# Six phases on one core: attention packing of four tiles and norms moved up, feed-forward weight loads split, weights of three phases loaded during the phase ahead

## The chip, the cores and the metric

The kernel runs on one core of a Trainium2 chip, in one launch. A core has five engines that run their own instruction streams: PE (matrix multiply, with PEld as its weight load), DVE (vector), ACT (scalar functions), POOL (general) and SP, which here does nothing but issue DMA transfers. They meet at semaphores. The metric is the device time of one execution, in microseconds.

## The reference

Four blocks follow each other, each added to its input and normalised over the 256 features (`D`), on 8 x 1024 tokens:

```python
x = L0_attn_h                       # (8, 1024, 256)
x = layernorm(x + attention(x))     # 16 heads of 16; q, k by exp map (sinh), softmax of the
                                    # Lorentz product: space_dot - q_time * k_time
x = layernorm(x + fp4_ffn(x))       # silu(gate) * up, then down, width 704
x = layernorm(x + mamba(x))         # in_proj, conv, selective scan, layernorm, gate, out_proj
x = layernorm(x + rwkv(x))          # sigmoid(xr Wr) * (relu(xk Wk)^2 Wv)
# in attention
log_map0(x) = arcsinh(|x|) / |x| * x          # exp_map0 with sinh, where |x| > 1e-7
q_time = sqrt(1 / curv + sum(q_hyp^2))
# in the feed-forward: x and every weight are quantised in blocks of 16
scale = max(max(abs(xb)) / 6, 1e-12); q = GRID[searchsorted(MID, abs(xb / scale))] * sign * scale
```

## The kernel before

Six phases run one after the other, each a `Phase` with its own SBUF, PSUM and semaphores. At its end a phase clears its semaphores and all engines meet at a barrier, so nothing of a phase begins before the whole of the one ahead is done. Intermediate results go through DRAM. In a phase, each engine's program is written out by hand in its own function (`projections`, `packing`, `step`, ...), and the order of those calls is the order on the engine.

**Attention** (`at`) takes 8 batches, 8 tiles of 128 tokens each. For one batch:

- *Projections*, t = 0 to 8: PE transposes the input (`at_hT`) and multiplies it into `at_ps_s`. DVE evacuates q and k (`at_qk`, L898) and v (`at_v`, L900) of tile t. ACT squares `at_qk` of tile t-1 (L651), and DVE sums the squares to `at_n` (L907).
- Work of the batch before is mixed in: ACT takes the deviations (`at_std`, L610) at t = 2, DVE their reciprocals at t = 3 (`scales`), and DVE normalises two tiles (`at_att`, L886) at each of t = 4 to 7 (`normed`).
- *Head series*: the sinh factors of four tiles at a time (`QUAD`), in two groups. `head_series` and `head_factors` are on DVE, `head_exps` (L616 to L619) and `head_times` (L624) on ACT; these two change ACT's function table, hence the rows ACT_TABLE_LOAD. Group 0 is worked out at t = 4 to 6 of the projections, group 1 at the start of the packing.
- *Packing*, t = 0 to 8: DVE multiplies q and k by their factors (`vectors`: `at_xv`, L850, L852). ACT rounds them to bf16 (`first_parts`: `at_part`, L631). DVE takes the rest (`rests`: `at_rest`, L869), ACT rounds that (L667), and both copy the parts into `at_pack`: DVE L859, L861 and L932 to L936, ACT L672 and L673. PE transposes the packs to `at_qkT`.
- *Heads*: scores, row maxima on DVE (L714), exponentials on ACT (L538), and the sum over v.

**Feed-forward** (`ff`) first quantises its weights on DVE in four lots: three of 4 x 256 columns from w_gate and w_up (`ff_wgu_raw`) and one of w_down (`ff_wd_raw`, 1408 columns). A lot is `divide` (L1015 to L1023), the magnitudes on ACT (L1027), `snap` (L1032, L1034) and `rescale` (L1039). PE turns the quantised weights, ACT copies them to `ff_wguT` and `ff_wdT` (L1274). All five loads count on one semaphore, and the first `divide` waits for all of them; SP issues them only after POOL has cleared the pads (`s_clear`). x follows in 16 pairs of tiles. For a pair p, `step` on PE makes gate and up of both halves (`gate_up`, L1206), ACT the silu (L1298), DVE the product `ff_hid` (L1372) and its quantisation (`ff_qh`), and PE in a later step the transposes and the product with w_down.

**Mamba input** (`si`), **scan** (`sc`), **Mamba output** (`so`) and **rwkv** (`rw`): `si`, `so` and `rw` begin on SP with their own weight loads (7, 5 and 5 of them) and then load x (`si_xb`, `so_xin` with `so_yin` and `so_uin`, `rw_xin`). PE turns the weights and then the first x.

The lines with which the first lot waits, and those with which SP starts feed-forward:

```python
sp.wait_ge(s_clear, 1)
...
dve.wait_ge(s_w, 5 * 16)
lots[0][0].divide(dve, lots[0][1]).then_inc(s_wn, 1)
```

Of the kernel before, what the change touches and what calls it, by code (L numbers as in the profile page):

```python
# [92 lines left out]
def attention_phase(nc, sh, ident, h, curv, wq, bq, wk, bk, wv, bv, wo, bo, x1):  # L93
# [34 lines left out]
    with Phase(nc, "at") as ph:  # L128
# [913 lines left out]
def fp4_phase(nc, sh, ident, x1, w_gate, w_up, w_down, x2):  # L1042
# [9 lines left out]
    with Phase(nc, "ff") as ph:  # L1052
# [33 lines left out]
        s_w = sem("weights_loaded")  # L1086
# [100 lines left out]
        def _(pe):  # L1187
            for n, (src, dst) in enumerate(turns):
                for lot in range(len(lots)):
                    if n == lot_turns[lot][0]:  # L1190
                        pe.wait_ge(s_wq, lot + 1)
                if n % 4 == 0 and n >= 16:
                    pe.wait_ge(s_wready, n - 12)
                rows, cols = dst.shape
# [1630 lines left out]
```

## Time and profile before

| | us |
|---|---|
| median of 3 runs | 5837.79 (5836.69 to 5843.51) |
| profiled execution | 5837.27, its span in the trace 5835.6 |
| mean granted TensorE clock | 0.807 of full speed |

| phase | from | us | PE busy | DVE busy | ACT busy | clock |
|---|---|---|---|---|---|---|
| attention | 0.00 | 2567.70 | 2251.07 | 1921.84 | 1568.43 | 0.93 |
| feed-forward | 2567.70 | 684.50 | 580.59 | 544.62 | 281.63 | 0.95 |
| Mamba input | 3252.20 | 594.50 | 279.39 | 524.09 | 435.05 | 0.69 |
| scan | 3846.70 | 1383.00 | 1213.22 | 1358.53 | 1162.87 | 0.50 |
| Mamba output | 5229.70 | 359.70 | 292.03 | 297.35 | 185.53 | 0.94 |
| rwkv | 5589.40 | 246.20 | 199.07 | 189.34 | 97.03 | 0.94 |

Busy is time in which an engine executes, so what is left of a phase is waiting. A clock of 1 is 2.4 GHz and 0.5 is 1.2 GHz, the two levels; a mean between them is a mixture. Over the span PE is busy 83%, DVE 83%, ACT 64%, POOL 19%.

### The profile page before, as it was taken

How to read it: one execution, taken by the hardware profiler on the slowest of the kernel's cores; microseconds unless marked ns; L12 is line 12 of the kernel's file. 1: busy time of each engine (PE TensorE's matmuls, PEld its weight loads, DVE VectorE, ACT ScalarE, POOL GpSimd, SP SyncE). 2: the span in 40 equal slices, each digit the busy share in tenths (PEclk: the TensorE clock that was granted, in tenths of full speed). 3: DMA queues.
4: the chain of work that ended last, by engine and by line, in shares of the span. 5: the costliest groups of instructions: out<-in, count | busy, mean ns of one | idle time of the engine just before them, and what ended most of it. 6: DMA issues, size and time to landing. Idle time of an engine off the chain costs nothing. (4 is left out here: it accounts for less than half of the span.)

```text
span 5835.6 us, 94542 instructions
## 1 busy us (share of the span) xinstructions
PE 4815.4 (83%) x27420; PEld 2055.4 (35%) x27420; DVE 4835.8 (83%) x10599; ACT 3730.5 (64%) x5401; POOL 1094.8 (19%) x1593
## 2 busy tenths in 40 slices
PE   6979798997979797968999645448888888878878
PEld 3333434343333434325666322201111111115555
DVE  6777786868687777758888599989999999988878
ACT  5656656666656565644444477768888888875534
POOL 0001010100000000101111000024444444435511
PEclk8989999998989898979999866655555555559999
DMA  0000000000000000001111244421111111125522
GB/s 26 1 8 9 9 8 9 9 1 16 1 16 1 16 1 8 1 26 36 43 40 40 67 141 148 137 89 49 48 50 51 51 48 51 51 68 178 174 80 72
DMA packets 198913, 273.64 MB, mean 47 GB/s; under 512 B 13989, under 2 KB 157989, under 8 KB 192454
## 3 DMA queue, kind: packets, MB, share of 16 engines
q1 hardware_dynamic: 181190, 252.90, 13.8%
q10 hardware_dynamic: 17408, 16.78, 0.8%
q8 instruction: 168, 2.75, 0.2%
q14 instruction: 147, 1.20, 0.1%
HBM read 151.14 MB, written 118.49 MB: 46 GB/s over the span
## 5 line engine op out<-in xcount | busy, mean ns | idle before, releaser
L714 DVE TENSOR_REDUCE at_nmax<-at_ps_t 128x1 f32<-128x512 f32 x2048 | 1337.9, 686 | 351.5 <-PE at_ps_t L366 338.4
L538 ACT ACTIVATE at_probsT<-at_ps_s 128x1024 f32<-128x1024 f32 x1024 | 992.3, 1021 | 621.6 <-PE at_ps_s L398 621.6
L366 PE MATMUL at_ps_t<-at_qkT 108*128 108x512 bf16 x2048 | 821.8, 403 | 38.5 <-DVE at_nmax L714 22.4
L2140 DVE SCALAR_TENSOR_TENSOR sc_decayed<-sc_da,sc_state 128x256 f32<-128x256 f32 x2048 | 775.6, 425 | 9.3 <-ACT sc_da L2095 8.3
L2102 ACT ACTIVATE sc_xd<-sc_ps_du,sc_bt 128x512 f32<-128x512 f32 x1024 | 650.8, 693 | 176.9 <-PE sc_ps_du L2043 176.9
L2150 DVE CUSTOM_DVE_ANT_0 sc_state<-sc_xd,sc_decayed 128x256 f32<-128x256 f32 x2048 | 760.4, 412 | 0.0
L2008 POOL TENSOR_SCALAR sc_xd<-sc_xd 128x1024 f32<-128x1024 f32 x512 | 533.1, 1041 | 803.6 <-ACT sc_xd L2102 803.6
L2032 PE MATMUL sc_da<-sc_parts,sc_sel 24*128 24x512 bf16 x1024 | 566.3, 609 | 117.4 <-DMA sc_sel<-sc_sel 81.1
L2043 PE MATMUL sc_ps_du<-sc_parts,sc_sel 24*128 24x512 bf16 x1024 | 565.0, 609 | 112.2 <-ACT sc_xd L2102 112.2
L388 PE MATMUL at_ps_s<-at_qkT 108*128 108x512 bf16 x2048 | 618.3, 385 | 15.0 <-ACT at_probsT L538 11.7
L2095 ACT ACTIVATE sc_da<-sc_da,sc_a_col 128x1024 f32<-128x1024 f32 x512 | 563.7, 1101 | 0.5 <-PE sc_da L2032 0.4
L407 PE MATMUL at_ps_o<-at_probsT,at_v 128*32 128x256 f32 x8192 | 550.4, 385 | 3.3 <-ACT at_probsT L538 2.2
L2054 PE MATMUL sc_ps_y<-sc_state,sc_cw 128*32 128x512 f32 x2048 | 495.4, 1061 | 3.3 <-DVE sc_state L2150 3.3
L297 POOL TENSOR_TENSOR at_pool_gate<-at_eps_col 128x1 f32<-128x1 f32 x128 | 24.9, 194 | 2229.3 <-DVE at_nbest L719 2229.3
L366 PEld LDWEIGHTS at_ps_t<-at_qkT 108*128 108x128 bf16 x2048 | 199.1, 97 | 514.5 <-DVE at_nmax L714 432.3
L2043 PEld LDWEIGHTS sc_ps_du<-sc_parts,sc_sel 24*128 24x128 bf16 x1024 | 82.7, 101 | 833.2 <-issue 429.6
L407 PEld LDWEIGHTS at_ps_o<-at_probsT,at_v 128*32 128x32 f32 x8192 | 213.0, 109 | 212.3 <-issue 114.8
L388 PEld LDWEIGHTS at_ps_s<-at_qkT 108*128 108x128 bf16 x2048 | 188.8, 98 | 215.3 <-ACT at_probsT L538 109.2
L398 PE MATMUL at_ps_s<-at_nrows,at_ones 32*128 32x512 bf16 x2048 | 203.4, 387 | 0.0
L2032 PEld LDWEIGHTS sc_da<-sc_parts,sc_sel 24*128 24x128 bf16 x1024 | 101.3, 99 | 285.0 <-DVE sc_decayed L2140 172.1
L1232 PE MATMUL ff_ps_d<-ff_wdT,ff_hqT 128*128 128x256 f32 (+1 forms) x768 | 193.8, 394 | 6.7 <-ACT ff_hqT L1305 4.2
L492 PE MATMUL at_ps_t<-identb,at_pack 128*108 128x128 bf16 x768 | 65.7, 253 | 158.9 <-DVE at_pack L936 108.4
(316 smaller groups left out, 7671.2 us busy)
## 6 DMA issues: line engine op xcount, KB each, us to landing
dt_parts<-si_pt SPq DMA_DIRECT2D x64, 384.0 KB, 2.6
du_parts<-si_pu SPq DMA_DIRECT2D x64, 384.0 KB, 3.2
sc_parts<-dt_parts SPq DMA_DIRECT2D x128, 192.0 KB
sc_parts<-du_parts SPq DMA_DIRECT2D x128, 192.0 KB
u_tok<-si_ut SPq DMA_DIRECT2D x8, 2048.0 KB, 8.3
y<-sc_yo SPq DMA_DIRECT2D x256, 64.0 KB
so_yin<-y SPq DMA_DIRECT2D x32, 512.0 KB
so_uin<-u_tok SPq DMA_DIRECT2D x32, 512.0 KB
```

Source lines behind the costliest of these rows:

```text
L366: nc.tensor.matmul(ps_t[c][:], qkT[0:KP, hd, t * P:(t + 1) * P], qkT[0:KP, H + hd, c * HALF:(c + 1) * HALF], start=True, stop=True).then_i ...
L388: nc.tensor.matmul(bank, qkT[0:KP, H + hd, c * P:(c + 1) * P], qkT[0:KP, hd, u * HALF:(u + 1) * HALF], start=True, stop=False)
L407: last = nc.tensor.matmul(out_bank[s * VW:(s + 1) * VW, 0:QS], v[:, c, hd, :], probsT[:, c % RING, s * QS:(s + 1) * QS], start=(c == 0), s ...
L538: nc.scalar.activation(probsT[:, c % RING, :], ps_s[c % 2][:], ACT.Exp).then_inc(s_exp, 1)
L714: nc.vector.tensor_reduce(nmax[:, par, c, t:t + 1], ps_t[c][:], AX_X, ALU.max, negate=True).then_inc(s_max, 1)
L2008: nc.gpsimd.tensor_scalar(x, x, INPUT_MAX, -INPUT_MAX, ALU.min, ALU.max).then_inc(s_clip, 1)
L2032: nc.tensor.matmul(da[q % 2][:, j], sel[0:KR, :], parts[0:KR, h, q % HP * 2 + j], start=True, stop=True).then_inc(s_rdt, 1)
L2043: nc.tensor.matmul(ps_du[:, j * HALF:(j + 1) * HALF], sel[Q1:Q1 + KR, :], parts[Q1:Q1 + KR, h, q % HP * 2 + j], start=True, stop=True).the ...
L2095: nc.scalar.activation(flat, flat, ACT.Exp, scale=a_col[:]).then_inc(s_da, 1)
L2102: nc.scalar.activation(xd[:, q % RING, j], ps_du[:, j * HALF:(j + 1) * HALF], ACT.Copy, scale=bt[:, bass.ds(2 * n + j, 1)]).then_inc(s_xd, 1)
L2140: nc.vector.scalar_tensor_tensor(decayed[:, ch], da[q % 2][:, j % 2, ch], DECAY_MIN, state[:, (j - 1) % SRING, ch], ALU.max, ALU.mult).the ...
L2150: nc.vector._custom_dve(bass.dve_ops.TENSOR_ADD_SAT, out=state[:, j % SRING, ch], in0=xd[:, q % RING, j % 2, ch], in1=decayed[:, ch], s0=S ...
```

## The change

Three parts. Their line numbers in the rows "now" are those of the changed kernel, which is longer (L651 is L669 there, L631 is L649, L667 is L684, L672 and L673 are L689 and L690, L624 is L642).

1. *Attention*: ACT's `deviations` stand at t = 0, DVE's `scales` at t = 1 and the `normed` pairs at t = 1 to 4. The first `first_parts` and `vectors` of a batch stand at t = 7 of the projections. `head_exps` and `head_times` of group 1 stand inside the packing, and so do DVE's `head_factors` and `head_time`.
2. *Feed-forward*: each of the five weight loads has its own semaphore, and a lot waits for its own loads. The w_gate load no longer waits for the pads. SP loads x ahead of w_down. DVE quantises w_down after x of pair 0, and PE turns it between its steps 0 and 1, into halves of `ps_t`.
3. *Loads*: the weights of `si` are loaded during feed-forward, those of `so` during the scan, those of `rw` during `so`, into SBUF that is kept from then on.

The class that keeps and loads a later phase's weights:

```diff
+class Ahead:
+    def load(self, sp):
+        for dst, src in self.loads:
+            sp.dma_start(dst, src, allow_slow_non_contiguous=True).then_inc(self.loaded, 16)
```

Attention, ACT (`projections` and `packing`):

```diff
-                    if t == 2 and before:
+                    if t == 0 and before:
                         deviations(b - 1)
...
+                    if t == QUAD + 3:
+                        first_parts(b, 0)
             def packing(b):
-                first_parts(b, 0)
-                head_exps(b, 1)
-                head_times(b, 1)
...
                     if t + 1 < TB:
                         first_parts(b, t + 1)
+                    if t == 0:
+                        head_exps(b, 1)
+                    if t == 1:
+                        head_times(b, 1)
```

Attention, DVE:

```diff
-                    if before and t == 3:
+                    if before and t == 1:
                         scales(b - 1)
-                    if before and 4 <= t:
-                        for n in range(2 * (t - 4), min(2 * (t - 3), TB)):
+                    if before and 1 <= t <= 4:
+                        for n in range(2 * (t - 1), 2 * t):
                             normed(n)
...
-                vectors(b, 0)
+                    if t == QUAD + 3:
+                        vectors(b, 0)
+                rests(b, 0)
                 head_series(b, 1)
-                rests(b, 0)
                 packed_first(b, 0)
                 vectors(b, 1)
-                head_factors(b, 1)
-                head_time(b, 1)
```

Feed-forward, SP:

```diff
-            sp.wait_ge(s_clear, 1)
...
+                if n == 0:
+                    sp.wait_ge(s_clear, 1)
...
-            sp.dma_start(wd_raw[:], w_down.rearrange("(o p) f -> p o f", p=P)).then_inc(s_w, 16)
             sp.dma_start(xin[:], x1_v[:, 0:2]).then_inc(s_x, 16)
+            sp.dma_start(wd_raw[:], w_down.rearrange("(o p) f -> p o f", p=P)).then_inc(s_w[4], 16)
+            ahead.load(sp)
```

Feed-forward, PE:

```diff
             step(0, False, False, True)
+            weights_turned(NGU, len(turns))
             step(1, False, True, True)
```

Feed-forward, DVE:

```diff
+        lot_loads = ((0,), (1, 2), (3,), (4,))
...
-            dve.wait_ge(s_w, 5 * 16)
-            lots[0][0].divide(dve, lots[0][1]).then_inc(s_wn, 1)
...
+            w_divided(0)
+            w_divided(1)
+            w_quantized(0)
+            w_divided(2)
+            w_quantized(1)
             x_divide(0)
+            w_quantized(2)
             x_snap(0)
+            w_divided(3)
+            w_quantized(3)
             step(0, True, False)
```

Scan, SP:

```diff
             sp.dma_start(sel[Q1:Q1 + KR, :], sel[0:KR, :]).then_inc(s_sel2, 16)
+            ahead.load(sp)
```

Mamba output, SP (the weight loads of `si` and `rw` go in the same way):

```diff
-            sp.dma_start(wz_raw[:], in_w[DI:2 * DI, :].rearrange("(m p) d -> p m d", p=P)).then_inc(s_w, 16)
-            sp.dma_start(wo_raw[:], out_w.rearrange("(o p) d -> p o d", p=P)).then_inc(s_w, 16)
-            for dst, src in ((g_bc, ln_g), (b_bc, ln_b), (d_bc, d_skip)):
-                sp.dma_start(dst[:], bcast_row(src, DI)).then_inc(s_w, 16)
...
             load_residual(0, 0)
+            next_ahead.load(sp)
             step(2, 0)
```

ACT at the end of the projections and the start of the packing of a batch, before:

```order
L651 ACTIVATE at_qk_sq<-at_qk 128x512 x2
L631 CAST at_part<-at_xv 128x576
L615 REGISTER_ALU
L616 ACTIVATE at_root<-at_x 128x128
L618 ACT_TABLE_LOAD
L618 ACTIVATE at_e_pos<-at_root 128x128
L619 ACTIVATE at_e_neg<-at_root 128x128
L624 ACT_TABLE_LOAD
L624 ACTIVATE at_timev<-at_timev,at_rc_col 128x128
L667 CAST at_part<-at_rest 128x576
L672 COPY at_pack<-at_part 128x16x18
L673 COPY at_pack<-at_part 128x32x18
```

and now:

```order
L669 ACTIVATE at_qk_sq<-at_qk 128x512
L649 CAST at_part<-at_xv 128x576
L669 ACTIVATE at_qk_sq<-at_qk 128x512
L684 CAST at_part<-at_rest 128x576
L689 COPY at_pack<-at_part 128x16x18
L690 COPY at_pack<-at_part 128x32x18
L649 CAST at_part<-at_xv 128x576
L633 REGISTER_ALU
L634 ACTIVATE at_root<-at_x 128x128
L636 ACT_TABLE_LOAD
L636 ACTIVATE at_e_pos<-at_root 128x128
L637 ACTIVATE at_e_neg<-at_root 128x128
```

The cast of the first tile's parts (L631, now L649) has moved ahead of the last Square, and the casts and copies of the first pack (L684 to L690) ahead of group 1's `at_root`, its table load and its two exponentials.

ACT in feed-forward, from the last copies of turned weights to the first `ff_gate`, before:

```order
L1274 COPY ff_wdT<-ff_ps_u 128x128 x8
L1274 COPY ff_wdT<-ff_ps_g 128x128 x2
L1274 COPY ff_wdT<-ff_ps_g 64x128 x2
L1027 ACTIVATE ff_qx_m<-ff_qx_xn 128x512
L1293 COPY ff_xqT<-ff_ps_x 128x512
L1298 ACT_TABLE_LOAD
L1298 ACTIVATE ff_gate<-ff_ps_g 128x704
```

and now, from the first x to the third `ff_gate`:

```order
L1329 COPY ff_xqT<-ff_ps_x 128x512
L1051 ACTIVATE ff_qh_m<-ff_qh_xn 128x1408
L1334 ACT_TABLE_LOAD
L1334 ACTIVATE ff_gate<-ff_ps_g 128x704
L1051 ACTIVATE ff_qx_m<-ff_qx_xn 128x512
L1334 ACTIVATE ff_gate<-ff_ps_g 128x704
L1329 COPY ff_xqT<-ff_ps_x 128x512
L1051 ACTIVATE ff_qh_m<-ff_qh_xn 128x1408
L1317 COPY ff_wdT<-ff_ps_t 128x128 x10
L1317 COPY ff_wdT<-ff_ps_t 64x128 x2
L1334 ACTIVATE ff_gate<-ff_ps_g 128x704
```

The copies of w_down's turned blocks (`ff_wdT`), which stood ahead of the first `ff_gate`, now stand behind the first hidden magnitude (the second `ff_qh_m` row, the first being w_down's own) and ahead of pair 1's first `ff_gate`.

SP at the start of feed-forward, before:

```order
L1149 DMA ff_wgu_raw<-in_L_ffn_w_gate 128x5x256
L1151 DMA ff_wgu_raw<-in_L_ffn_w_gate 64x256
L1149 DMA ff_wgu_raw<-in_L_ffn_w_up 128x5x256
L1151 DMA ff_wgu_raw<-in_L_ffn_w_up 64x256
L1152 DMA ff_wd_raw<-in_L_ffn_w_down 128x2x704
L1153 DMA ff_xin<-x 128x2x256
L1155 DMA ff_xin<-x 128x2x256
```

and now:

```order
L1182 DMA ff_wgu_raw<-in_L_ffn_w_gate 128x5x256
L1186 DMA ff_wgu_raw<-in_L_ffn_w_gate 64x256
L1182 DMA ff_wgu_raw<-in_L_ffn_w_up 128x5x256
L1186 DMA ff_wgu_raw<-in_L_ffn_w_up 64x256
L1187 DMA ff_xin<-x 128x2x256
L1188 DMA ff_wd_raw<-in_L_ffn_w_down 128x2x704
L73 DMA si_in_raw<-in_L_attn_in_proj_w 128x4x256
L73 DMA si_xp_raw<-in_L_attn_x_proj_w 32x512
L73 DMA si_xp_raw<-in_L_attn_x_proj_w 1x512
L73 DMA si_cw<-in_L_attn_conv_w 128x4x4
```

x (`ff_xin`) of pair 0 has moved ahead of w_down, and the loads of `si` (three more of them follow, before x of pair 1) stand behind it.

## Rows read from the trace of the kernel before

**Rows 1.** By windows, one for each of four phases: busy us (instructions), clock, DMA share.

```profile
2567.70:3252.20 684.50, 580.59 (x2340) 379.47 (x2340) 544.62 (x800) 281.63 (x422) 117.20 (x67) 0.95 0.13 40
...
3846.70:5229.70 1383.00, 1213.22 (x4096) 207.96 (x4096) 1358.53 (x4100) 1162.87 (x1602) 562.96 (x592) 0.50 0.18 50
5229.70:5589.40 359.70, 292.03 (x1168) 191.50 (x1168) 297.35 (x640) 185.53 (x325) 175.05 (x129) 0.94 0.50 169
```

**Rows 2.** Timeline of DVE, fourth batch: start, length, instruction, [idle before, releaser].

```profile
981.04 0.75 DVE L898 SCALAR_TENSOR_TENSOR at_qk<-at_ps_s,at_coef,at_bias 128x512 f32<-128x512 f32 x1 [1.07 <-PE at_ps_s L479]
...
992.76 0.73 DVE L886 TENSOR_SCALAR at_att<-at_hbo,at_mv,at_rstd 128x256 f32<-128x256 f32 x2
...
1012.49 0.76 DVE L869 TENSOR_TENSOR at_rest<-at_xv,at_part 128x576 f32<-128x576 f32 x1 [0.61 <-ACT at_part L631]
```

**Rows 3.** The whole run, L869 and L932: idle before them, times, until which releaser.

```profile
  ACT at_part L631: 4.8, 8
...
  ACT at_part L667: 2.9, 8
```

**Rows 4.** Timeline of ACT, same batch, around the start of the packing.

```profile
1000.44 0.63 ACT L651 ACTIVATE at_qk_sq<-at_qk 128x512 f32<-128x512 f32 x1 [2.00 <-DVE at_v L900]
1002.98 0.67 ACT L631 CAST at_part<-at_xv 128x576 bf16<-128x576 f32 x1 [1.91 <-DVE at_xv L852]
...
1003.91 1.28 ACT L618 ACT_TABLE_LOAD   x1
1005.21 0.31 ACT L618 ACTIVATE at_e_pos<-at_root 128x128 f32<-128x128 f32 x1
```

**Rows 5.** Timelines of DVE, then PE, then ACT, start of feed-forward.

```profile
2577.82 1.22 DVE L1015 TENSOR_REDUCE ff_qw_amax<-ff_wgu_raw 128x64 f32<-128x1024 f32 x1 [15.78 <-DMA ff_wd_raw<-in_L_ffn_w_down]
...
2610.16 0.69 DVE L1015 TENSOR_REDUCE ff_qx_amax<-ff_xin 128x32 f32<-128x512 f32 x1 [0.17 <-issue]
...
2614.21 0.69 DVE L1032 SCALAR_TENSOR_TENSOR ff_qx_xn<-ff_qx_m,ff_qx_xn 128x512 f32<-128x512 f32 x1 [1.65 <-ACT ff_qx_m L1027]
...
2626.02 0.89 DVE L1372 TENSOR_TENSOR ff_hid<-ff_ps_u,ff_gate 128x704 f32<-128x704 f32 x1 [10.35 <-ACT ff_gate L1298]
...
2627.06 2.61 PE L1206 MATMUL ff_ps_g<-ff_wguT,ff_xqT 128*128 128x512 f32 x8 [1.86 <-DVE ff_hid L1372]
...
2644.16 5.02 PE L1206 MATMUL ff_ps_g<-ff_wguT,ff_xqT 128*128 128x512 f32 x8 [5.18 <-DVE ff_hid L1372]
...
2638.48 1.38 ACT L1027 ACTIVATE ff_qh_m<-ff_qh_xn 128x1408 f32<-128x1408 f32 x1 [4.55 <-DVE ff_qh_xn L1023]
...
2651.59 0.76 ACT L1298 ACTIVATE ff_gate<-ff_ps_g 128x704 f32<-128x704 f32 x1 [3.47 <-PE ff_ps_u L1206]
```

**Rows 6.** Start of the Mamba input phase: PE's timeline, and landing of x (1 MB).

```profile
3263.13 1.12 PE L1594 MATMUL si_ps<-identf,si_xb 128*128 128x128 f32 x4 [0.36 <-ACT si_xpT L1645]
...
DMA to landing us min/median/max: 6.3/10.0/10.3
```

**Rows 7.** Start of Mamba output: timelines of DVE and POOL, landing of x (256 KB).

```profile
5242.12 1.29 DVE L2451 BATCH_NORM_STATS2 so_ystats<-so_yin 128x6 f32<-128x512 f32 x2 [20.59 <-DMA so_yin<-y]
...
5243.53 1.27 POOL L2289 TENSOR_TENSOR so_skip<-so_uin,so_d_bc 128x512 f32<-128x512 f32 x1 [13.74 <-DMA so_uin<-u_tok]
...
DMA to landing us min/median/max: 2.5/2.7/10.4
```

**Rows 8.** Start of rwkv: timeline of PE, landing of x (512 KB).

```profile
5594.96 1.97 PE L2639 MATMUL rw_ps_t<-identf,rw_w_raw 128*128 128x128 f32 x8 [11.75 <-DMA rw_mu<-in_L_ffn_mu_k]
...
5598.46 0.77 PE L2650 MATMUL rw_ps_t<-identf,rw_xin 128*128 128x128 f32 x5 [0.68 <-ACT rw_wT L2689]
...
DMA to landing us min/median/max: 3.7/3.8/5.0
```

**Rows 9.** By windows, two equal stretches of heads, columns as in rows 1.

```profile
1360.05:1597.68 237.63, 230.90 (x1907) 87.21 (x1906) 174.40 (x311) 143.39 (x184) 25.58 (x97) 0.96 0.02 6
1994.65:2229.75 235.10, 228.39 (x1902) 86.12 (x1902) 174.07 (x311) 143.02 (x183) 25.59 (x97) 0.97 0.02 6
```

More of the change, by code:

```diff
@@ L55, in __exit__, with __init__, sb @@
         self.nc.all_engine_barrier()
+class Ahead:
+    def __init__(self, nc, keep, tag):
+        self.nc, self.keep, self.tag = nc, keep, tag
+        self.loaded = nc.alloc_semaphore(f"{tag}_weights_loaded")
+        self.loads = []
+    def sb(self, name, shape, *copies):
+        t = self.keep.enter_context(self.nc.sbuf_tensor(f"{self.tag}_{name}", shape, F32))
+        self.loads += [(dst(t), src) for dst, src in copies]
+        return t
+    def load(self, sp):
+        for dst, src in self.loads:
+            sp.dma_start(dst, src, allow_slow_non_contiguous=True).then_inc(self.loaded, 16)
 def make_constants(nc, keep):
@@ L1039, in rescale, with fp4_phase @@
         return engine.tensor_tensor(self.blocks(dst), self.blocks(self.xn[:]), self.wide(self.scale), ALU.mult)
-def fp4_phase(nc, sh, ident, x1, w_gate, w_up, w_down, x2):
+def fp4_phase(nc, sh, ident, x1, w_gate, w_up, w_down, x2, ahead):
     identf, _ = ident
@@ L1084, in fp4_phase @@
         ps_d = psum("ps_d", [P, 2, D])
-        s_w = sem("weights_loaded")
+        s_w = [sem(f"weights_loaded{n}") for n in range(5)]
         s_clear = sem("pads_cleared")
@@ L1187, in _, with weights_turned @@
         def _(pe):
[L1188 to L1194, printed above, removed]
-                nc.tensor.transpose(banks[n // 4 % 4][0:rows, n % 4 * P:n % 4 * P + cols], src,
-                                    identf[0:src.shape[0], 0:src.shape[0]]).then_inc(s_wturned, 1)
-            pe.wait_ge(s_wready, len(turns))
+            def weights_turned(first, end):
+                for n in range(first, end):
+                    src, dst = turns[n]
+                    for lot in range(len(lots)):
+                        if n == lot_turns[lot][0]:
+                            pe.wait_ge(s_wq, lot + 1)
+                    if n % 4 == 0 and 16 <= n < NGU:
+                        pe.wait_ge(s_wready, n - 12)
+                    if n == NGU + 8:
+                        pe.wait_ge(s_wready, NGU + 4)
+                    rows, cols = dst.shape
+                    nc.tensor.transpose(turn_bank(n)[0:rows, n % 4 * P:n % 4 * P + cols], src,
+                                        identf[0:src.shape[0], 0:src.shape[0]]).then_inc(s_wturned, 1)
+                pe.wait_ge(s_wready, end)
+            weights_turned(0, NGU)
             def gate_up(p, u):
@@ L1273, in w_turned @@
                     rows, cols = dst.shape
-                    nc.scalar.copy(dst, banks[n // 4 % 4][0:rows, n % 4 * P:n % 4 * P + cols]).then_inc(s_wready, 1)
-            for lot in range(len(lots)):
-                w_magnitude(lot)
-                if lot >= 2:
-                    w_turned(lot - 2)
-            w_turned(len(lots) - 2)
-            w_turned(len(lots) - 1)
+                    nc.scalar.copy(dst, turn_bank(n)[0:rows, n % 4 * P:n % 4 * P + cols]).then_inc(s_wready, 1)
             def x_magnitude(p):
@@ L2524, in _, with rwkv_weights, rwkv_phase @@
             schedule(dve, first, step, last_steps)
-def rwkv_phase(nc, sh, ident, x3, w_r, w_k, w_v, mu_r, mu_k, out):
+def rwkv_weights(nc, keep, sh, w_r, w_k, w_v, mu_r, mu_k):
+    KD, D = sh.KD, sh.D
+    ahead = Ahead(nc, keep, "rw")
+    w_raw = ahead.sb("w_raw", [P, 3, KD, D], *[(lambda t, n=n: t[:, n], w.rearrange("(o p) i -> p o i", p=P))
+                                               for n, w in enumerate((w_r, w_k, w_v))])
+    mu = ahead.sb("mu", [P, 2, KD], *[(lambda t, n=n: t[:, n], m.rearrange("(k p) -> p k", p=P))
+                                      for n, m in enumerate((mu_r, mu_k))])
+    return ahead, w_raw, mu
+def rwkv_phase(nc, sh, ident, x3, weights, out):
     identf, _ = ident
@@ L2539, in rwkv_phase @@
         sb, psum, sem = ph.sb, ph.psum, ph.sem
-        w_raw = sb("w_raw", [P, 3, KD, D])
+        ahead, w_raw, mu = weights
         wT = sb("wT", [P, 3, KD, D])
-        mu = sb("mu", [P, 2, KD])
         om = sb("om", [P, 2, KD])
@@ L2561, in rwkv_phase @@
         ps_v = [psum(f"ps_v{k}", [P, HALF]) for k in range(2)]
-        s_w = sem("weights_loaded")
+        s_w = ahead.loaded
+        ph.sems.append(s_w)
         s_wt = sem("weights_turned")
```

110 lines of the change are left out of this document (68 added, 42 removed).

## The prediction

> **What bounds the kernel now.** I read the windows by phase first, since the six phases run one after the other and a barrier stands between them: what one phase gains at its start, no other phase can take back, and only the engine that ends last in a stretch counts. The scan (3846.7 to 5229.7 us) runs at half clock with DVE busy 1358.53 of 1383.00 us [rows 1]. The change adds five DMA issues on SP there and touches no instruction of DVE, so I expect nothing there. The gains must come from two kinds of place: the eight batches of attention, and the first 6 to 30 us of the four other phases.
>
> Next the timeline of DVE in one batch of attention, from the projections to the packing. In the first four projection tiles DVE waits 1.07 us for PE before each `at_qk` (L898). From tile 4 on it does not wait: there pairs of `at_att` norms (L886) stand between the evacuations and push them back. At the packing DVE waits for ACT before the second L869, 0.61 us [rows 2]. The sums by line say that this happens in each of the 8 batches, and that there is such a wait before L932 as well: 4.8 and 2.9 us in all, 0.60 and 0.36 a batch [rows 3]. From 1012.49 on DVE has no wait worth naming until the scores, so a microsecond taken off DVE before that point arrives there.
>
> Then the starts of the phases. Feed-forward: DVE sits idle until 2577.82, released by the w_down load, the last of five, though its first lot reads only w_gate. Mamba input, output and rwkv begin with weight loads ahead of x on the same SP queue [rows 5 to 8].
>
> **The change part by part.**
>
> *Attention.* Three of the four `at_att` pairs leave the DVE-bound tiles 5 to 7 and go into tiles 1 to 3, where 1.07 us of waiting takes them in. A pair costs 0.64 net (its row is 0.73 long, but the next instruction starts 0.64 after it), so 3 x 0.64 = 1.9 us a batch [rows 2]. The fourth stays in tile 4. The two packing waits go too, since ACT's `first_parts(0)` now runs a tile earlier and `head_exps` no longer stands ahead of the L667 cast: 0.36 + 0.60 = 1.0. Against that one new wait: `at_n` of tile 7 needs the Square of tile 7, which ACT now issues behind the cast L631. Cast 0.67 and Square 0.63 [rows 4], both after `vectors(0)` on DVE, make 1.3 us in which DVE is held, and behind it in DVE's order stand `rests(0)` and all of the second head series. Net 1.9 + 1.0 − 1.3 = 1.6 a batch. Batch 0 has no norms behind it, so it loses what the others gain (0.1): 7 x 1.6 = **11.2**. Unknown is whether ACT, which now interleaves the second `head_exps` with the packing, holds DVE elsewhere. From below: the 1.0 of waits comes back in another place and leaves 0.6 a batch, 4. From above: the new wait is half hidden, 2.2 a batch, 15. `deviations` two tiles earlier costs nothing as long as its table load and ACTIVATE, 1.6 us by the same rows, fit between the third and the fourth `at_hT`; if they don't, PE's fourth tile is late by the rest, which is in the low end.
>
> Here a rule speaks against the change. In the trace the table load inside the packing took 1.28 us and the ACTIVATE behind it began 1.30 after its start, so no drain is seen beyond the load, and I price a switch at 1.3 [rows 4]. The Trainium skill, "ScalarE: Activation LUTs", section "What ACT_TABLE_LOAD costs", sets about 1283 ns for the load and some 1380 ns of drain besides. By it the two switches that now stand between packing casts would make DVE wait about 1.4 us more in each batch, and attention would give 0.2 a batch, 1.5 in all. The duration agrees with this case's row, the drain does not, and the row decides.
>
> *Feed-forward.* The first lot waits for w_gate alone (640 KB). Bounds from landing times of other loads: 256 KB 2.5 [rows 7], 512 KB 3.7, median 3.8 [rows 8], 1 MB 6.3 at least [rows 6]. Between them I take 4.4, so DVE begins at 2572.1 and not 2577.82. From 2577.82 to 2610.16 it works without a gap, 32.3 us for four lots, w_down included, and x(0) follows. Now w_down comes behind x(0) but still ahead of the first `ff_hid` in DVE's order: 32.3 + 3.9 for x(0) (2.4 from 2610.16 to the wait of 1.65 that the lots now fill, and two snaps, 1.5) + 1.5 of waiting for ACT's magnitude of w_down (1.38 for the same width, at 2638.48). So `ff_hid` of the first half pair is at 2572.1 + 37.7 = 2609.8 against 2626.02: 16.2 earlier. PE is not late for it: gate and up of x(0), 5.1 us at full clock and 7.5 after an idle stretch, wait for three lots and x(0) alone, which DVE has done some 8 us before `ff_hid`.
>
> Then some is given back. PE turns w_down between step 0 and step 1 and waits for ACT's copies, which stand behind ACT's magnitude of the hidden pair 0. That magnitude began 12.46 after `ff_hid` (2626.02 to 2638.48); the same after 2609.8 is 2622.3. It takes 1.4, the copies of 12 turned blocks some 2.4, so gate and up of pair 1's first half begin near 2626.3. PE has then been idle for most of 10 us, and I let its first eight matmuls take 5.02 and not 2.61, as in the row at 2644.16, which stood behind an idle 5.18. With 2.5 for up, 0.8 for the silu and 1.0 from `ff_hid` to the next gate, the gate of its second half starts at 2635.6, at full clock ends with its up at 2640.7, and the silu of 2651.59 comes there: **10.9** earlier [rows 5]. So 5.3 of the 16.2 are given back. Range 7 to 14: 7 if w_gate takes the 6.3 of a 1 MB load and the next gate is slow too (1.9 + 2.4), 14 if the copies hide and the clock holds.
>
> *Mamba input.* Seven weight loads are gone from the start, and x(0), 1 MB, is first in the queue. The weights are in SBUF, so PE and ACT turn them while x is on its way (3 us). Loads of this size landed in 6.3 at best, beside other traffic; scaling the 512 KB load by the 1.41 us that the second half of a pair took (5243.53 − 5242.12) gives 5.2. I take 5.9, nearer to the row of its own size: PE's first x transposes at 3258.1 against 3263.13 [rows 6]: **5.0** (3.4 to 6.3).
>
> *Mamba output.* Without 1.8 MB ahead of it, x lands at 2.5 to 2.7, y and u 1.4 us apart behind it, 4.1 and 5.5, or one step later if u and y share with the second set of loads: 5.5 and 6.9. In the middle, y at 5234.5 and u at 5236.0 against 5242.12 and 5243.53: **7.5** (6.5 to 8.3) [rows 7].
>
> *Rwkv.* Turning the weights takes 5594.96 to 5598.46, 3.5 us, and starts at 5589.45: 5592.95. x, 512 KB, lands at 3.8: 5593.25, the later one. Against 5598.46 that is **5.2**; at the longest landing, 5.0, it is 4.0 [rows 8].
>
> *At no cost.* The loads moved ahead are 17 issues of some 0.45 us on SP. In feed-forward they stand behind x(0) and w_down, ahead of x(1), which SP may not load before DVE has taken x(0); in the scan behind the first loads and ahead of the first turn's; in the output phase ahead of step 2, whose data comes up a pair later. Without that cover each would cost its issues, 3.5, 2.4 and 2.4 us.
>
> Sum: 11.2 + 10.9 + 5.0 + 7.5 + 5.2 = 39.8. The profiled execution took 5837.27 (span 5835.6 and 1.67 around it), 0.5 under the median of 5837.79. From the median: **5798.0 us**.
>
> **The rivals.** (a) Attention gives nearly nothing: the wait moves to a packing instruction behind a table switch on ACT. One switch of 1.28 [rows 4] that nothing hides eats 1.3 of the 1.6 in each batch and leaves 0.3, 2 in all; the starts give their 28.6: 5807. For it speaks that ACT and DVE both gain work between the same two rows; against, that ACT waits 1.9 and 2.0 us before the two rows where it does so [rows 4]. The page of the Trainium skill named above would put this case at 5808. (b) The starts give a third only, because the steady loop is bound by DMA (share 0.50 in the output phase [rows 1]) and takes the lead back: 11.2 + 9.5, so 5817. Against it: half of the DMA time is free there. (c) Slower: the heads of attention run with PE at either clock. Two equal stretches of heads took 237.63 us at a mean granted clock of 0.96 and 235.10 at 0.97: 0.01 of the clock, some 5 us more at the lower level, goes with 2.5 us [rows 9]. If the tighter packing leaves PE idle at a point where its clock falls and stays down longer, each batch pays. To end 0.2% slower (11.7 us, about what a measurement here can tell from no change) it must eat 39.8 + 11.7 = 51.5 over 7 batches, 7.4 each, or 0.03 of the clock in each: 5850. Nothing in the order makes PE idle longer in the packing. (d) The loads are not ahead in effect, since the phases still wait on something as late: 5830 to 5838, no change.
>
> **How the numbers follow.** Forecast 0.80; (a) 0.10; (b) 0.05; (c) 0.02; (d) 0.03. The range runs over the bounds of the sum: all low 4 + 7 + 3.4 + 6.5 + 4.0 = 25, 5813; all high 15 + 14 + 6.3 + 8.3 + 5.5 = 49, 5789, a little more for overlaps that I did not count: 5786 to 5814, which takes in (a). Faster by more than 0.2%: the forecast, (a) and (b), less a little, 0.94; within 0.2% 0.04; slower 0.02.
>
> **What would show it.** In the timeline of a batch: `at_n` of tile 7 with a wait of about 1.3 for ACT, no wait before the first `at_rest`, scores 1.6 earlier counted from the first projection. In feed-forward: DVE's first row 4.4 after the phase's start, `ff_hid` 42 after it and the PE gate behind a wait for ACT's w_down copies. First x transposes 5.9, 5 to 6.5 and 3.8 us after the starts of the last three phases. The scan unchanged. Three things would make the prediction wrong: a wait of over 1 us for ACT at a new place in the packing, a granted clock in the heads that is lower than before, a w_gate that lands later than 6 us.

## The result, and the profile after

The changed kernel takes 5797.65 us (median of 4 runs, 5795.42 to 5802.10) against 5837.24 for the kernel before: a ratio of 0.9932, 95% interval 0.9921 to 0.9944. The forecast was 5798.0, so 39.8 less; measured are 39.6. When the two kernels ran again side by side (e10 below) it was 34.3 less, a ratio of 0.9941 (0.9927 to 0.9955). So the sum is right to about 5 us, and that the first comparison meets it to 0.2 is luck. Its terms were each off by a little, and one term was missing.

The profiled execution took 5799.44 us, 37.8 less than the one before. The windows by phase say where, with the columns of [rows 1]; each window begins with the first row of its phase:

```profile
0.00:2555.78 2555.78, 2261.77 (x18192) 1012.10 (x18192) 1920.80 (x3898) 1569.74 (x2158) 207.26 (x789) 0.93 0.03 8
2555.78:3233.33 677.55, 580.87 (x2340) 379.00 (x2340) 543.33 (x800) 281.57 (x422) 117.14 (x66) 0.96 0.14 42
3233.33:3821.04 587.71, 279.63 (x844) 134.74 (x844) 523.96 (x776) 434.90 (x747) 0.11 (x2) 0.69 0.39 130
3821.04:5204.48 1383.44, 1212.83 (x4096) 208.22 (x4096) 1358.53 (x4100) 1161.40 (x1602) 561.89 (x592) 0.50 0.19 51
5204.48:5557.28 352.80, 292.01 (x1168) 192.40 (x1168) 294.10 (x640) 185.78 (x325) 174.14 (x130) 0.95 0.50 169
5557.28:5797.73 240.45, 198.68 (x780) 138.96 (x780) 189.26 (x385) 97.10 (x147) 30.70 (x18) 0.95 0.21 70
```

Against the table of the kernel before: attention 2567.70 to 2555.78, 11.9 less; feed-forward 684.50 to 677.55, 7.0; Mamba input 594.50 to 587.71, 6.8; the scan 1383.00 to 1383.44, nothing; Mamba output 359.70 to 352.80, 6.9; rwkv 246.20 to 240.45, 5.8.

**Attention.** DVE's timeline of the same batch as in [rows 2]:

```profile
976.79 0.75 DVE L919 SCALAR_TENSOR_TENSOR at_qk<-at_ps_s,at_coef,at_bias 128x512 f32<-128x512 f32 x1 [1.96 <-PE at_ps_s L497]
...
985.19 0.75 DVE L919 SCALAR_TENSOR_TENSOR at_qk<-at_ps_s,at_coef,at_bias 128x512 f32<-128x512 f32 x1 [0.42 <-PE at_ps_s L497]
...
1003.02 0.69 DVE L928 TENSOR_REDUCE at_n<-at_qk_sq 128x32 f32<-128x512 f32 x1 [1.27 <-ACT at_qk_sq L669]
1003.62 0.75 DVE L890 TENSOR_TENSOR at_rest<-at_xv,at_part 128x576 f32<-128x576 f32 x1
...
1019.72 0.75 DVE L890 TENSOR_TENSOR at_rest<-at_xv,at_part 128x576 f32<-128x576 f32 x1
```

The wait for PE before the fourth `at_qk` is 0.42 where it was 1.07, as before the third in [rows 2], since a pair of `at_att` now fills the rest. The first new thing to see is the 1.27 before the last `at_n`: it waits for ACT's Square. The second is that the first `at_rest` has no wait, nor has any other `at_rest` of the run; the answer for L890 names no releaser where [rows 3] named 4.8 us. From the first `at_qk` (976.79) to the fourth `at_rest` (1019.72) it is 42.93 us. Before, it was 44.54, between these two rows:

```profile
975.44 0.75 DVE L898 SCALAR_TENSOR_TENSOR at_qk<-at_ps_s,at_coef,at_bias 128x512 f32<-128x512 f32 x1 [1.96 <-PE at_ps_s L479]
...
1019.98 0.76 DVE L869 TENSOR_TENSOR at_rest<-at_xv,at_part 128x576 f32<-128x576 f32 x1
```

ACT's timeline, as in [rows 4]:

```profile
1001.79 0.67 ACT L649 CAST at_part<-at_xv 128x576 bf16<-128x576 f32 x1 [2.65 <-DVE at_xv L873]
1002.37 0.62 ACT L669 ACTIVATE at_qk_sq<-at_qk 128x512 f32<-128x512 f32 x1
...
1008.74 1.28 ACT L636 ACT_TABLE_LOAD   x1
1010.03 0.31 ACT L636 ACTIVATE at_e_pos<-at_root 128x128 f32<-128x128 f32 x1
```

The Square starts 0.58 after the cast of parts did, right behind it; so the 1.27 is one cast and one Square. The table load now stands between casts of the packing. It takes 1.28, and the exponential behind it starts 1.29 after it. DVE has no wait behind it.

**Feed-forward.** DVE, PE and ACT at the start of the phase (2555.78), as in [rows 5]:

```profile
2561.13 1.22 DVE L1039 TENSOR_REDUCE ff_qw_amax<-ff_wgu_raw 128x64 f32<-128x1024 f32 x1 [10.99 <-DMA ff_wgu_raw<-in_L_ffn_w_gate]
...
2587.44 1.61 DVE L1039 TENSOR_REDUCE ff_qh_amax<-ff_wd_raw 128x88 f32<-128x1408 f32 x1
...
2599.19 0.89 DVE L1418 TENSOR_TENSOR ff_hid<-ff_ps_u,ff_gate 128x704 f32<-128x704 f32 x1 [0.63 <-ACT ff_gate L1334]
...
2623.66 0.89 DVE L1418 TENSOR_TENSOR ff_hid<-ff_ps_u,ff_gate 128x704 f32<-128x704 f32 x1 [7.29 <-ACT ff_gate L1334]
```

```profile
2613.72 1.12 PE L1235 MATMUL ff_ps_t<-identf,ff_wd_q 128*128 128x128 f32 x4 [6.39 <-ACT ff_wdT L1317]
2615.67 4.80 PE L1248 MATMUL ff_ps_g<-ff_wguT,ff_xqT 128*128 128x512 f32 x8 [0.84 <-ACT ff_wdT L1317]
...
2624.70 2.60 PE L1248 MATMUL ff_ps_g<-ff_wguT,ff_xqT 128*128 128x512 f32 x8 [1.86 <-DVE ff_hid L1418]
```

```profile
2611.64 1.38 ACT L1051 ACTIVATE ff_qh_m<-ff_qh_xn 128x1408 f32<-128x1408 f32 x1 [4.55 <-DVE ff_qh_xn L1047]
2612.92 1.43 ACT L1317 COPY ff_wdT<-ff_ps_t 128x128 f32<-128x128 f32 x8
...
2629.71 0.76 ACT L1334 ACTIVATE ff_gate<-ff_ps_g 128x704 f32<-128x704 f32 x1 [2.19 <-PE ff_ps_u L1248]
```

DVE starts 5.35 after the phase did and is released by w_gate. It comes to w_down's lot (2587.44) with no wait; the first `ff_hid` is 43.4 after the phase's start, where it was 58.3 (2626.02 less 2567.70). Then PE waits 6.39 for ACT's first copies of w_down (2612.92), and these stand behind the hidden magnitude of 2611.64. The first `ff_hid` of pair 1 (2623.66) has waited 7.29. The silu of the second half of pair 1 is at 2629.71, 73.9 after the start against 83.9 before: 10.0 earlier.

The phase as a whole gained only 7.0. What is lost on the way shows in the loop. The phase has 64 tiles, so 32 pairs (not 16, as the part on the kernel before says), and 29 turns of the loop. From the ninth to the 57th `ff_hid`, 24 turns, it is 457.9 us, and before 455.2: 19.08 a turn against 18.97. DVE's rows in one turn, in the middle of the phase, and the sum for that line over the run:

```profile
2917.75 1.62 DVE L1039 TENSOR_REDUCE ff_qh_amax<-ff_hid 128x88 f32<-128x1408 f32 x1
2919.56 0.21 DVE L1041 TENSOR_SCALAR ff_qh_scale<-ff_qh_amax 128x88 f32<-128x88 f32 x1 [0.19 <-issue]
```

```profile
  issue: 5.8, 29
```

Before, the same two rows were:

```profile
2900.20 1.62 DVE L1015 TENSOR_REDUCE ff_qh_amax<-ff_hid 128x88 f32<-128x1408 f32 x1
2901.89 0.21 DVE L1017 TENSOR_SCALAR ff_qh_scale<-ff_qh_amax 128x88 f32<-128x88 f32 x1
```

There `ff_qh_scale` followed in 1.69, with no wait in its row. Now it follows in 1.81 and has 0.19 in front of it, 29 times, put down to "issue": the engine waited for nothing that the profile shows.

**The later phases.** The first x transposes of Mamba input, the first rows on y and u in Mamba output, the first x transposes of rwkv, as in [rows 6 to 8]:

```profile
3238.67 3.65 PE L1649 MATMUL si_ps<-identf,si_xb 128*128 128x128 f32 x16 [2.79 <-DMA si_xb<-x]
```

```profile
5209.05 1.28 DVE L2512 BATCH_NORM_STATS2 so_ystats<-so_yin 128x6 f32<-128x512 f32 x2 [12.76 <-DMA so_yin<-y]
...
5212.19 1.27 POOL L2350 TENSOR_TENSOR so_skip<-so_uin,so_d_bc 128x512 f32<-128x512 f32 x1 [7.61 <-DMA so_uin<-u_tok]
```

```profile
5561.19 1.94 PE L2716 MATMUL rw_ps_t<-identf,rw_xin 128*128 128x128 f32 x8 [1.07 <-ACT rw_wT L2755]
```

They come 5.34, 4.57, 7.71 and 3.91 after the starts of their phases, where it was 10.94, 12.42, 13.83 and 9.03.

The row of rwkv names ACT's copies of the turned weights, but they didn't end that wait. This is the last of the copies, and the landing of the first x, which was issued at the phase's start (5557.28):

```profile
5560.15 0.58 ACT L2755 COPY rw_wT<-rw_ps_k 128x512 f32<-128x512 f32 x1 [0.27 <-PE rw_ps_k L2705]
...
rw_xin<-x SPq DMA_DIRECT2D x1, 512.0 KB, 3.8
```

The copy was through at 5560.73 and x there at 5561.1; the transposes began at 5561.19. Before, the last copy was through at 5598.41, 0.05 ahead of them. So x is what PE waits for now.

### The profile page after: what moved, and what is told of

Read it like the earlier page. It is cut to its first block and busy times, and to the rows that moved or that the text cites. A ratio compares the mean times of both kernels' runs of the same rounds, so it can differ in the third digit from the quotient of the medians.

```text
span 5797.7 us, 94545 instructions
## 1 busy us (share of the span) xinstructions
PE 4825.8 (83%) x27420; PEld 2065.4 (36%) x27420; DVE 4830.0 (83%) x10599; ACT 3730.5 (64%) x5401; POOL 1091.2 (19%) x1593
## 5 line engine op out<-in xcount | busy, mean ns | idle before, releaser
L497 PE MATMUL at_ps_s<-at_wqkvT,at_hT 128*128 128x512 f32 (+1 forms) x512 | 176.0, 492 | 9.4 <-DVE at_v L921 4.7
```

## The experiments

Below, *stretch* is the time from the first `at_qk` of a batch to its fourth `at_rest` (the value of batches 2 to 7, which agree within 0.03; the first and the last differ by up to 2.3 and 0.23), *turn* the mean over 24 turns of the feed-forward loop, and *second half* the time from POOL's second memset of feed-forward to the `ff_hid` of pair 1's second half. All are differences of rows of the profiled execution.

| run | us (median, range, runs) | ratio to before (95%) | stretch | second half | turn |
|---|---|---|---|---|---|
| before | | | 44.54 | 84.23 | 18.97 |
| changed | 5797.65 (5795.42 to 5802.10, 4) | 0.9932 (0.9921 to 0.9944) | 42.93 | 74.26 | 19.08 |
| e1 | 5826.95 (5821.85 to 5833.48, 10) | 0.9980 (0.9970 to 0.9990) | 42.95 | 84.70 | 18.97 |
| e2 | 5829.05 (5822.04 to 5836.55, 10) | 0.9985 (0.9976 to 0.9995) | 42.79 | 84.36 | 18.97 |
| e3 | 5830.52 (5824.18 to 5835.53, 10) | 0.9989 (0.9979 to 0.9998) | 44.54 | 73.74 | 19.08 |
| e4 | 5816.81 (5814.40 to 5825.28, 8) | 0.9968 (0.9957 to 0.9978) | 44.54 | 84.45 | 18.97 |
| e5 | 5789.51 (5785.97 to 5793.22, 4) | 0.9919 (0.9903 to 0.9936) | 41.82 | 74.66 | 19.08 |
| e6 | 5799.80 (5797.53 to 5803.60, 4) | 0.9935 (0.9919 to 0.9952) | 42.94 | 69.98 | 19.08 |
| e7 | 5794.02 (1) | | 42.94 | 73.72 | 18.97 |
| e8 | 5794.63 (1) | | 42.95 | 74.94 | 18.97 |
| e9 | 5784.92 (5782.14 to 5790.71, 5) | 0.9912 (0.9899 to 0.9926) | 41.82 | 68.40 | 18.97 |
| e10 | 5802.50 (5799.42 to 5803.36, 5) | 0.9941 (0.9927 to 0.9955) | 42.94 | 74.41 | 19.08 |

The kernel before took 5836.12 (median of 29 runs) beside e1 to e4, 5835.66 (7) beside e5 to e8 and 5836.81 (9) beside e9 and e10.

### e1: attention alone

The attention part of the change on the kernel before, none of the rest.

```diff
-                    if t == 2 and before:
+                    if t == 0 and before:
                         deviations(b - 1)
...
+                    if t == QUAD + 3:
+                        first_parts(b, 0)
...
```

> The attention part alone, on the kernel before: packing of the first tile a tile earlier, norms at tiles 1 to 4. My theory: from the first at_qk of a batch to its fourth at_rest 1.6 us less in batches 2 to 8 (44.5 to 42.9), 0.1 more in batch 1, so 11 us off the span, at_n of tile 7 waiting 1.3 for ACT. Rival, the gain of attention in the changed kernel came from the heads' clock and not from the packing: the stretch to the fourth at_rest unchanged, gain 0 to 5. Feed-forward as before, 684.0 from its first memset to that of the next phase; if the feed-forward loop is slowed by where code lies and not by its own change, it is longer here by up to 3.

The stretch is 42.95, with the 1.3 before `at_n`; the first batch has 42.61 against 42.22. POOL's second memset of feed-forward comes 11.6 earlier (2568.14 to 2556.57), and feed-forward is as it was (684.6, turn 18.97). The eight stretches together are 10.5 shorter, so the theory holds, and the rival, by which the stretch stays as it was, fell. Not all of the 11.6 is the edit's: the heads, which it doesn't touch, took 4.0 less in this profile than in that of the kernel before.

### e2: the norms alone

```diff
-                    if t == 2 and before:
+                    if t == 0 and before:
                         deviations(b - 1)
...
-                    if before and t == 3:
+                    if before and t == 1:
                         scales(b - 1)
-                    if before and 4 <= t:
-                        for n in range(2 * (t - 4), min(2 * (t - 3), TB)):
+                    if before and 1 <= t <= 4:
+                        for n in range(2 * (t - 1), 2 * t):
                             normed(n)
```

> Of the attention part only the norms (deviations at t = 0, scales at t = 1, pairs at t = 1 to 4); packing as before. My theory: three pairs of 0.64 leave the tiles that DVE bounds, so 1.9 us less to the fourth at_rest in batches 2 to 8 (44.5 to 42.6), 13.5 in all, more than the whole attention part gives (11), since packing's own move is worth 1.0 less a new wait of 1.3. Rival, the gain sits in the packing's move: norms alone give nothing, 0 to 2 us in all.

The stretch is 42.79, 1.75 less than before and 0.15 less than with the whole attention part. DVE's rows still have the old wait:

```profile
1010.66 0.76 DVE L869 TENSOR_TENSOR at_rest<-at_xv,at_part 128x576 f32<-128x576 f32 x1 [0.61 <-ACT at_part L631]
...
1018.15 0.76 DVE L869 TENSOR_TENSOR at_rest<-at_xv,at_part 128x576 f32<-128x576 f32 x1
```

So the norms are worth 1.75 a batch, and moving the first tile's packing costs 0.15. What is missing to 1.9 lies at the last `at_n`: without the pair ahead of it, DVE is there before the Square is through (999.70), and `at_n` begins at 999.73, 0.78 after the one ahead of it, where back to back it would be 0.60. The times of e1 and e2 lie too near each other to tell this; the rows do.

### e3: feed-forward alone

The feed-forward part of the change on the kernel before, without the next phase's loads.

```diff
             sp.dma_start(xin[:], x1_v[:, 0:2]).then_inc(s_x, 16)
+            sp.dma_start(wd_raw[:], w_down.rearrange("(o p) f -> p o f", p=P)).then_inc(s_w[4], 16)
...
             step(0, False, False, True)
+            weights_turned(NGU, len(turns))
```

> The feed-forward part alone, on the kernel before, without the loads of the next phase. My theory: the start gains 10 at the silu of the second pair, the rest of the phase keeps it or loses 3 as in the changed kernel (0.11 us in each of 28 turns of the loop, where DVE waits before at L1041 for nothing that the profile shows). If that loss comes from where the loop's instructions lie on DVE, it is here as large, smaller or gone, but the same in each turn; if from the loads of the next phase or their SBUF, it is gone here: 684.0 to 674. Others: attention and the later phases as before.

The second half comes 10.5 earlier, the phase ends 7.3 earlier (676.7 against 684.0), and a turn takes 19.08 with the same 0.19 before `ff_qh_scale`, 29 times (29 turns, not 28). The loss belongs to this part and not to the loads.

### e4: the loads alone

```diff
             sp.dma_start(wd_raw[:], w_down.rearrange("(o p) f -> p o f", p=P)).then_inc(s_w, 16)
             sp.dma_start(xin[:], x1_v[:, 0:2]).then_inc(s_x, 16)
+            ahead.load(sp)
             sp.wait_ge(s_xtaken, 1)
...
```

> The loads alone, on the kernel before: weights of three phases one phase ahead. My theory: 6.7 from Mamba input, 6.9 from Mamba output, 5.7 from rwkv, 19 us in all; scan and feed-forward unchanged. Rival, the loads cost feed-forward its loop (0.11 us a turn): feed-forward 3 us longer, 16 in all.

19.3 us by the medians. From the start of Mamba input to the scan's first matmul 7.2 less (606.32 to 599.16), Mamba output 6.4 (359.73 to 353.28), rwkv 5.5 (246.14 to 240.66); feed-forward's turn unchanged. The rival fell. The three parts alone add up to 9.2 + 5.6 + 19.3 = 34.1; together they gave 39.6 in the first comparison and 34.3 in e10.

### e5: the Square first

```diff
-                    if t == QUAD + 3:
-                        first_parts(b, 0)
             def packing(b):
+                first_parts(b, 0)
                 for t in range(TB + 1):
```

> The changed kernel with one swap on ACT: the Square of tile 7 stands ahead of the first cast of parts, as it could run while DVE still makes at_xv. My theory, that the new wait of 1.27 before at_n of tile 7 is the price of the packing's move: at_n then runs at once, at_rest waits some 0.3 for the cast, and the fourth at_rest comes 1.0 earlier in every batch (42.9 to 41.9): 8 us faster. Rival, that ACT is the bound of the packing and the wait only changes its place (the cast is late instead of the Square, then the part rounded behind it): 0 to 2 us, the fourth at_rest where it was.

```profile
969.39 0.75 DVE L918 SCALAR_TENSOR_TENSOR at_qk<-at_ps_s,at_coef,at_bias 128x512 f32<-128x512 f32 x1 [1.96 <-PE at_ps_s L497]
...
994.26 0.68 DVE L927 TENSOR_REDUCE at_n<-at_qk_sq 128x32 f32<-128x512 f32 x1
995.10 0.76 DVE L889 TENSOR_TENSOR at_rest<-at_xv,at_part 128x576 f32<-128x576 f32 x1 [0.16 <-ACT at_part L649]
...
1011.21 0.75 DVE L889 TENSOR_TENSOR at_rest<-at_xv,at_part 128x576 f32<-128x576 f32 x1
```

`at_n` waits for nothing, the first `at_rest` 0.16, and the stretch is 1.1 shorter in every batch, the first one too (42.35 to 41.25). That makes 8.9 us. The median is 8.1 under that of the changed kernel; each against the kernel before beside it, the two are 46.2 and 39.6 less. With the Square first, the stretch is 0.97 under that of the norms alone (e2), so without its new wait the packing's move gives the 1.0 that the forecast had for it. The rival fell: ACT doesn't bound the packing here. The Square had been ready to run since `at_v`, and stood behind a cast that was waiting for DVE.

### e6: the copies early

```diff
-            def step(p, x_after, hidden_before, norm_before, first_hidden=False):
+            def step(p, x_after, hidden_before, norm_before, first_hidden=False, weights=False):
                 silu(p, 0)
...
                 if hidden_before:
                     hT_store(p - 1, 1, first_hidden)
+                if weights:
+                    w_turned(3)
                 h_magnitude(p)
...
-            step(0, True, False, False)
-            w_turned(3)
+            step(0, True, False, False, weights=True)
```

> The changed kernel with ACT's copies of w_down's turned blocks ahead of the first hidden magnitude. My theory, that these copies make PE wait 6.4 and give back what the start gained: PE's second batch of w_down turns comes near 2608 by the clock of the changed kernel and not 2613.72, gate and up of pair 1 near 2610 and not 2615.67, and the first ff_hid of pair 1 5 to 6 us earlier; the phase ends 5 earlier. Rival, DVE's snap of the first hidden pair (to 2616.4) or the clock of PE after its idle time holds the same place: the ff_hid of pair 1 1 to 2 earlier at most.

```profile
2609.93 0.66 PE L1235 MATMUL ff_ps_t<-identf,ff_wd_q 128*128 128x128 f32 x4 [0.48 <-ACT ff_wdT L1317]
2611.43 2.63 PE L1248 MATMUL ff_ps_g<-ff_wguT,ff_xqT 128*128 128x512 f32 x8 [0.84 <-ACT ff_wdT L1317]
...
2619.44 5.03 PE L1248 MATMUL ff_ps_g<-ff_wguT,ff_xqT 128*128 128x512 f32 x8 [3.01 <-DVE ff_hid L1419]
```

PE's second batch of turns waits 0.48 and not 6.39, and the first `ff_hid` of pair 1 comes 7.2 earlier (60.2 against 67.4 after the memset), more than expected. It now stands right behind DVE's snap, with no wait. Only 4.3 of the lead is left at the second half, for which PE, after an idle 3.01, takes 5.03 for eight matmuls that took 2.63 in the row above. The windows of these two rows have the granted clock, the third number from the end:

```profile
2611.43:2614.06 2.63, 2.63 (x9) 1.67 (x10) 2.15 (x3) 0.30 (x1) 0.00 (x0) 1.00 0.00 0
2619.44:2624.47 5.03, 5.03 (x9) 2.97 (x10) 3.96 (x7) 0.63 (x1) 1.81 (x1) 0.50 0.07 17
```

It is 1.00 in the one and 0.50 in the other, so 2.4 of the lead go to PE's lower level. The phase ends 3.8 earlier (673.3). The theory holds: the copies were the wait. The rival's price, 1 to 2 earlier at most, was wrong, but DVE's snap and PE's clock do take some of the lead back. The time of the whole, 5799.8, doesn't show the 3.8.

### e7 and e8: one and three more instructions on DVE

```diff
+            for n in range(1):
+                nc.vector.memset(pad_col[:, n:n + 1], 0.0)
             w_divided(0)
```

e8 has `range(3)`. `pad_col` is a column of its own, allocated behind all other tiles of the phase.

> The changed kernel with one more instruction on DVE (a 128x1 memset of a column of its own) at the start of feed-forward, so that the loop's instructions lie one place further. Theory, that the 0.11 us before ff_qh_scale in each turn of the loop comes from where the loop lies in DVE's instructions: the wait vanishes or moves to another row of the loop. Rival, that it comes from semaphores, data or the engines around: it stays at ff_qh_scale, 0.19 in each turn, and the loop takes the same.

> As the run with one more instruction on DVE, with three. Theory of the place of the code: the wait is at another row than with one, or gone, and a turn of the loop is up to 0.11 shorter. Rival: no difference from the changed kernel but the three memsets, under 0.5 us.

DVE's rows in a turn of e7:

```profile
2910.27 1.62 DVE L1039 TENSOR_REDUCE ff_qh_amax<-ff_hid 128x88 f32<-128x1408 f32 x1
2911.97 0.21 DVE L1041 TENSOR_SCALAR ff_qh_scale<-ff_qh_amax 128x88 f32<-128x88 f32 x1
```

With one more instruction and with three the wait is gone: `ff_qh_scale` follows in 1.70, no row of the loop on DVE has a wait but the two for ACT that it has in the changed kernel too, and a turn is 18.97 again, as before the change. The loop's instructions, their data and the semaphores are those of the changed kernel, and the memsets are done long before the loop begins. So the 0.11 a turn comes from where the loop's instructions lie. Which boundary it is, no run here shows.

### e9 and e10: all three edits, beside the changed kernel

> The changed kernel with the Square of tile 7 first, the copies of w_down's turned blocks early and one more instruction on DVE ahead of the feed-forward loop. If the three are independent, their savings add: 8.8 in attention (1.1 a batch), 3.8 in feed-forward's start, 3.1 in its loop (28 turns of 0.11), 15.7 in all against the changed kernel: 5782. Rival: the earlier start of feed-forward's second pair and the shorter turn meet at the same bound (DVE), and only one of them counts: 5785.

> The changed kernel once more, beside the version with the three edits on the same chip, so that the two can be compared: 5797 to 5800, with a feed-forward turn of 19.08 and the fourth at_rest 42.9 after the first at_qk.

5784.92 against 5802.50 on the same chip: 17.6 less, where 15.7 were expected. The stretch (41.82), the second half (68.40) and the turn (18.97) are each as in the runs of one edit or better. From POOL's second memset to the last `ff_hid` feed-forward takes 636.4 against 645.9 in e10, 9.5 less: the earlier second half (6.0) and the shorter turns (29 of some 0.12) both count, and the rival fell. Only the end of the phase gives some back in this profiled execution. It comes 5.3 earlier than in e10 (672.0 against 677.3), as PE was slow in the last pairs:

```profile
3195.19 1.54 PE L1266 MATMUL ff_ps_t<-identf,ff_hq 128*128 128x128 f32 x6 [4.47 <-POOL ff_hq L1062]
3197.67 5.79 PE L1274 MATMUL ff_ps_d<-ff_wdT,ff_hqT 128*128 128x256 f32 x12 [0.94 <-ACT ff_hqT L1341]
...
3205.86 5.33 PE L1274 MATMUL ff_ps_d<-ff_wdT,ff_hqT 128*128 128x256 f32 x12 [0.94 <-ACT ff_hqT L1341]
```

Both products with w_down take over 5 us. In the changed kernel the last one took 3.05, as in the ten other profiles:

```profile
3217.33 4.76 PE L1274 MATMUL ff_ps_d<-ff_wdT,ff_hqT 128*128 128x256 f32 x12 [0.94 <-ACT ff_hqT L1341]
...
3223.83 3.05 PE L1274 MATMUL ff_ps_d<-ff_wdT,ff_hqT 128*128 128x256 f32 x12 [0.94 <-ACT ff_hqT L1341]
```

The mean granted clock of e9's 16 us there (3195.0 to 3211.3) is 0.52: PE was at its lower level nearly to the end of the phase. That is one execution's.

## Why the prediction was right, and where it was off

- *Attention, 11.2.* The phase gained 11.9. The stretch gave 1.61 in each of batches 2 to 7 and 1.32 in the last, 11.0 in all, against 1.6 in each of the seven; the first batch lost 0.13, against 0.1. The new wait was priced at 1.3 and is 1.27. Inside the net the terms were off: the norms give 1.75 and not 1.9, and the packing's move costs 0.15 and not 0.3 (e2). A reading under it was loose: before the first five `at_qk` DVE waited 1.96, 1.66, 1.07, 1.07 and 0.95, and not 1.07 before each of four; a pair of 0.64 had room all the same. What the phase has beyond the stretches is not of the change: it began 1.0 later (first `at_qk` 29.9 against 28.9), and the heads, from first to last row maximum, took 1706.0 over the batches against 1708.3. In the twelve profiles that sum lies between 1701.3 and 1708.5, whatever was edited.
- *The table switch.* Rows with the load inside the packing now exist: the load takes 1.28, the next instruction starts 1.29 after it, and DVE has no wait behind it. e1 gave 9.2. So rival (a) fell. The Trainium skill, "ScalarE: Activation LUTs", section "What ACT_TABLE_LOAD costs", sets about 1283 ns for the load and some 1380 ns of drain besides. The estimate from it left 1.5 us for attention; the load's time agrees with the row, no drain is seen in it, and the measurement decides.
- *Feed-forward, 10.9.* This is the step that failed in size. The start itself gave 10.0: w_gate landed at 5.35 after the phase's start and not at 4.4 (in the eight profiles with the new start DVE begins at 4.5 to 6.0), and the first `ff_hid` waited 0.63 for the gate, which the forecast had early. Of 14.9 then gained 5.0 are given back at w_down's copies, against 5.3. The missing term is the loop: the forecast let the gain at pair 1 pass to the end of the phase, and some 3.2 of it (29 turns of 0.11) went to the place of the code (e7, e8).
- *Mamba input, 5.0.* x was there at 5.34 and not 5.9, 5.6 less at the first transposes. The phase gained 6.8. The lead at the first transposes of a batch is 5.6 in the first three batches, 8.7 in the fourth and 6.8 in the last; why it grows was not tried and stays open.
- *Mamba output, 7.5.* y came at 4.57 (forecast 4.8), u at 7.71 (forecast 6.3, and 6.9 at the latest): seven more loads are issued in the 5 us behind u's own, but that they hold it up is only argued. The phase gained 6.9.
- *Rwkv, 5.2.* The first transposes came at 3.91, 5.1 less, and the phase gained 5.8. As forecast, the turned weights were ready first (3.45 after the start, forecast 3.5) and x was the later one (3.8, as forecast), though the row names the copies. Why the phase gained some 0.6 more than its start was not tried.
- *At no cost.* The scan is 0.4 longer (1383.4; in the four profiles without the loads it is 1382.8 to 1383.4), and e4's feed-forward is within 0.2 of that before: the issues there show no cost. Those in the output phase may be part of u's lateness.

So the total was met better than its terms. In the profiled executions it is 37.8 against 39.8: the forecast was too high by 3.9 in feed-forward, 0.6 in Mamba output and 0.4 in the scan, and too low by 1.8 in Mamba input, 0.7 in attention and 0.6 in rwkv. That these nearly cancel is luck, and so is that the medians differ by 39.6: single runs of the changed kernel spread by 6.7 us, and e10 has 34.3. Of the rivals, (b) and (d) are excluded by e3 and e4, where the starts alone gave 5.6 and 19.3, and (c) by the granted clock of attention, 0.93 before and after.

## What to carry to other kernels

When work is moved ahead on an engine, look at what was ready to run and now stands behind something that isn't: the Square cost 1.1 us a batch that way, the w_down copies 4 to 7 us once, and both could be had back by another order alone. A sum of small starts and stalls, each read from its own row, held here to a few us; what it misses is what no row of the kernel before can show, so compare the turn of every loop after a change, also of loops that weren't edited. A row's releaser is a guess where an instruction waits for two things: look when the one named was done. Where a loop's turn is longer by the same bit in each turn, with a wait put down to nothing, move its code by an instruction before looking for another cause.

## What the runs showed that was not expected

- A loop on DVE lost 0.11 us in each turn (19.08 against 18.97) when its instructions lay at another place in the program, and got it back with one or three more in front.
- PE's rows after idle times of a few us can be twice as long, and then fall back: eight matmuls took 5.03 after an idle 3.01, at a granted clock of 0.50, and 2.63 in another row of the same start, at 1.00 (e6). At the end of a phase that can last: both of the last products in e9 took over 5 us, where the changed kernel had 4.76 and 3.05.
- The heads of attention, which no edit touched, vary by 7 us in 1700 between executions.
